# Six border steps moved from the end to the front of each edge aggregation of a graph network

**Profile.** One profiled execution on the slowest core, in us unless ns is written; L12 is line 12 of the kernel. 1 busy time (PEld: TensorE's weight loads), 2 busy tenths in 40 slices (PEclk: granted clock), 3 DMA queues, 4 the chain that ended last, 5 costly groups with the idle time before them and its releaser, 6 DMA issues. The chain is left out here.

```text
span 6585.0 us, 91321 instructions
## 1 busy us (share of the span) xinstructions
PE 4899.5 (74%) x22060; PEld 3601.8 (55%) x22061; DVE 4371.6 (66%) x8953; ACT 1839.1 (28%) x5180; POOL 3473.7 (53%) x3669
## 2 busy tenths in 40 slices
PE   1456766777767774699767777777887868999999
PEld 1345555555555552499534444455555546666665
DVE  8987887878878888733566666667667666333333
ACT  7322322322322322244310000012222216333333
POOL 0117777777777775155157777777777743000000
PEclk8678888888888886799888888887778768999999
DMA  1012222222222222322555555555555533000001
GB/s 59 16 38 62 56 57 58 56 57 58 57 57 56 58 57 61 109 70 70 155 144 138 140 138 139 140 141 147 147 149 147 146 107 77 5 5 10 5 5 39
DMA packets 383750, 532.66 MB, mean 81 GB/s; under 512 B 123359, under 2 KB 244214, under 8 KB 383478
## 3 DMA queue, kind: packets, MB, share of 16 engines
q0 software_dynamic: 139648, 299.92, 19.1%
q1 hardware_dynamic: 243958, 231.21, 11.8%
HBM read 473.88 MB, written 56.96 MB: 81 GB/s over the span
## 5 line engine op out<-in xcount | busy, mean ns | idle before, releaser
L877 POOL DMA_INDIRECT got<-table,st_idx x3232 | 3075.4, 952 | 1012.2 <-issue 903.7
L955 PE MATMUL ps_sum<-weighted,hot 128*128 128x260 f32 x6464 | 1853.0, 445 | 178.0 <-DVE acc L1027 173.4
L955 PEld LDWEIGHTS ps_sum<-weighted,hot 128*128 128x128 f32 x6464 | 1387.3, 225 | 594.0 <-DVE acc L1027 264.2
L1027 DVE TENSOR_TENSOR acc<-acc,ps_sum 128x260 f32 x1664 | 705.9, 424 | 745.8 <-PE ps_sum L955 609.4
L940 PE MATMUL ps_score<-score_split,hot_t 128*128 x3232 | 246.3, 184 | 978.9 <-DVE z L1007 952.3
L1019 DVE TENSOR_TENSOR weighted<-got,ps_weight 128x2048 f32<-128x2048 f32 x404 | 921.3, 2280 | 4.3 <-ACT weighted L915 0.8
L940 PEld LDWEIGHTS ps_score<-score_split,hot_t 128*128 128x128 bf16 x3232 | 190.7, 100 | 1160.6 <-issue 1142.0
L912 ACT ACTIVATE ps_weight<-z 128x32 f32<-128x32 f32 x404 | 81.2, 201 | 2655.7 <-DVE z L1007 2655.7
L3056 DVE SCALAR_TENSOR_TENSOR x_res<-ps_yf,comb,x_res 128x256 f32 x392 | 189.6, 484 | 637.9 <-PE ps_yf L2964 637.9
L978 DVE TENSOR_TENSOR hot<-ps_score,row_loc 128x1024 f32<-128x1024 f32 x404 | 491.6, 1217 | 3.5
L2944 PE MATMUL ps_hf<-acc,ws_f 128*128 (+2 forms) x896 | 348.0, 542 | 6.3 <-ACTq L2991 6.3
(11 more groups left out here) (531 smaller groups left out, 7362.4 us busy)
## 6 DMA issues: line engine op xcount, KB each, us to landing
spread<-row_list SPq DMA_DIRECT2D x404, 256.0 KB
got<-table,st_idx POOLq DMA_INDIRECT x3232, 2.8
gate_xin<-ball_rows SPq DMA_DIRECT2D x98, 128.0 KB, 2.3
got_y_e<-y_rows SPq DMA_DIRECT2D x10, 896.0 KB
table<-row_e SPq DMA_DIRECT2D x50, 130.0 KB, 3.1
ball_rows<-xt SPq DMA_DIRECT2D x10, 640.0 KB, 4.7
mix_xin<-ball_rows SPq DMA_DIRECT2D x49, 128.0 KB, 2.0
xn_rows<-xs_m SPq DMA_DIRECT2D x49, 128.0 KB, 1.7
```

Of the source, the lines that this page charges most:

```text
L877: pool.indirect_dma_start(got[:, r, k, :], None, table, bass.IndirectOffsetOnAxis(ap=st_idx[:, r, k:k + 1], axis=0))\
L955: last = nc.tensor.matmul(ps_g[:, p % 2, 0:AW], hot[:, r % 2, k, :], weighted[:, r % 2, k, :], start=(k == n * p), stop=(k == n * p + n - 1))
L1027: nc.vector.tensor_tensor(acc[:, ds(b * AW, AW)], acc[:, ds(b * AW, AW)], ps_g[:, p % 2, 0:AW], ALU.add).then_inc(added, 1)
```

**Timings so far.**

| | us |
|---|---|
| time, median of 3 runs (6582.39 to 6586.98) | 6582.67 |
| the profiled execution's own time | 6586.9 |
| its span in the trace | 6585.0 |
| VectorE busy | 4371.6 (66%) |
| TensorE matmul busy | 4899.5 (74%) |
| GpSimd busy | 3473.7 (53%) |
| of that the gathers (L877), 3232 instructions | 3075.4 |

**Computes.**

```python
# layer 0: 64-wide features shared by 4 heads; row = src, col = dst of an edge
hW = h @ W + b;  s = hW @ a_src.T;  d = hW @ a_dst.T
e = leaky_relu(s[row, head] + d[col, head], 0.2)
ex = exp(e - segment_max(e, row)[row])
alpha = ex / segment_sum(ex, row)[row]
out[:, head] = segment_sum(alpha[:, None] * hW[col], row)      # 6250 segments
# layer 1: the same form, with 4 heads of 64 features of their own
e = exp(e - max(e, axis=0))
h_new = segment_sum(Wh_j * (e / (segment_sum(e, row)[row] + 1e-15)), row) + Wh
```

**Change tried.** The border steps become steps 0 to 5 of a pass, and the pair steps 6 to 201. The sort stage puts the 48 border tiles into places 0 to 47 of its lists and the pair tiles behind them. The first group of the list then holds the border tiles, so the groups are turned and stored in the order 1, 2, 3, 0, and the group that waits for the second half of the listing has four times 128 tiles instead of 80 tiles. Turn 1 of the second pass, which now holds two border steps and two pair steps, is written out instead of standing in the loop.

```diff
-STEPS = PAIR_STEPS + SINGLES // KT
+SINGLE_STEPS = SINGLES // KT
+STEPS = PAIR_STEPS + SINGLE_STEPS
 LISTS = ((0, 4), (4, 8), (8, 12), (12, 13))
+LIST_ORDER = (1, 2, 3, 0)
...
-                for c, (g0, g1) in enumerate(LISTS):
-                    pe.wait_ge(listed, 1 if g1 * P <= 2 * PAIRS else 2)
+                for c in LIST_ORDER:
+                    g0, g1 = LISTS[c]
+                    pe.wait_ge(listed, 1 if g0 * P >= SINGLES else 2)
...
-                        link(nc.vector.tensor_copy(g.pair_block[:, :], block_of[0:1, :]))
+                        nc.vector.tensor_copy(g.pair_block[:, SINGLES:ENTRIES], block_of[0:1, 0:PAIRS])
+                        link(nc.vector.tensor_copy(g.pair_block[:, 0:SINGLES], block_of[0:1, PAIRS:ENTRIES]))
...
-                list_edges(0, 2 * PAIRS, of[:, 0:2 * PAIRS], other[:, 0:2 * PAIRS], block_of[:, 0:PAIRS])
+                list_edges(SINGLES, TILES, of[:, 0:2 * PAIRS], other[:, 0:2 * PAIRS], block_of[:, 0:PAIRS])
...
-                list_edges(2 * PAIRS, TILES, of[:, 2 * PAIRS:TILES], other[:, 2 * PAIRS:TILES], None)
+                list_edges(0, SINGLES, of[:, 2 * PAIRS:TILES], other[:, 2 * PAIRS:TILES], None)
...
         def entries(i):
-            return KT // 2 if not isinstance(i, int) or i < PAIR_STEPS else KT
+            return KT // 2 if not isinstance(i, int) or i >= SINGLE_STEPS else KT
         def first_entry(i):
-            if not isinstance(i, int) or i < PAIR_STEPS:
-                return i * (KT // 2)
-            return PAIRS + (i - PAIR_STEPS) * KT
+            if not isinstance(i, int) or i >= SINGLE_STEPS:
+                return i * (KT // 2) + SINGLE_STEPS * (KT // 2)
+            return i * KT
...
-    spans = ((1, OUT_AT - 1, "keys"), (OUT_AT - 1, OUT_AT, "last keys"),
+    spans = ((1, 2, "keys"), (2, OUT_AT - 1, "keys"), (OUT_AT - 1, OUT_AT, "last keys"),
```

More of the change, by code:

```diff
@@ L35 @@
 SORTED = -(-EJ // P) * P
-assert SINGLES % KT == 0 and PAIR_STEPS % STEP_RING == 0
+assert SINGLES % KT == 0 and PAIR_STEPS % STEP_RING == 0 and STEP_RING < SINGLE_STEPS <= 2 * STEP_RING
 D = 256
@@ L490, in _ @@
                 guest.spill(sp)
-                for c, (g0, g1) in enumerate(LISTS):
-                    sp.wait_ge(list_kept, c + 1)
+                for n, c in enumerate(LIST_ORDER):
+                    g0, g1 = LISTS[c]
+                    sp.wait_ge(list_kept, n + 1)
                     rows = min(P, TILES - g0 * P)
@@ L547, in _ @@
                     nc.scalar.copy(to, ps[:, c, 0:(g1 - g0) * P]).then_inc(key_kept, 1)
-                for c, (g0, g1) in enumerate(LISTS):
+                for n, c in enumerate(LIST_ORDER):
+                    g0, g1 = LISTS[c]
                     rows = min(P, TILES - g0 * P)
-                    act.wait_ge(list_turned, c + 1)
+                    act.wait_ge(list_turned, n + 1)
                     nc.scalar.copy(rows_t[0:rows, g0:g1, :], ps[0:rows, c, 0:(g1 - g0) * P].rearrange("p (q n) -> p q n", n=P)).then_inc(list_kept, 1)
```

**Outcome.** The edit saved 0.51% of the run time.

The changed kernel takes 6548.89 us in the median of five runs (6545.86 to 6556.9) against 6582.67 us of five runs of the kernel before: a ratio of 0.9949, 95% interval 0.9936 to 0.9963, or 33.8 us less. The run that was profiled took 6545.86 us, with a span of 6544.0 us. It is the fastest of its five, and the profiled run of before is one of the two slowest of its five, so the traces differ by 41.0 us, more than the medians do.

What follows compares the result with a forecast made beforehand. The prediction took GpSimd's gathers to set the pace within a pass, with VectorE's lag exposed at the ends. It summed 6582.7 - 10 - 21 + 1.5 = 6553 us, range 6541 to 6566.

Steps and rivals of the forecast that it cites:

- The gathers set the pace: Within a pass: GpSimd issues 1,616 gathers back to back, about 1.25 us each and 10.0 us a step, setting the pace.
- The border steps' extra sums lay open at the end: End of a pass: nothing hides VectorE's lag from slower border steps; 22 and 39 us pass after the data land.
- The size: Ends of both passes: with a pair step last, 12 and 18 us remain after landing, a gain of 10 and 21.
- the ends: Behind the last landing of each pass: moving border steps away saves 10 us in the first, 21 in the second.
- some lag left from the guest: End of a pass with a pair step last: VectorE still lags about 2 us in the first pass, 8 in the second.
- the last landings: End of each pass, kernel before: the last gathered rows land near 2530 and 5369 us.
- 10 us from landing to the last add without lag: Last pair step of a pass: 3 us from landing to scaling, then 7 us for its scaling and four sums.
- The front: Start of a pass: six border steps put VectorE about 19 us behind; the ring's some 40 us keeps gathers from stalling.
- The counter-case: Start of either pass: lag empties the ring, gathers stop nearly 19 us, about 6591 us in all; chance of slower 0.03.
- The sort's tail: Sort stage ahead of the passes: its longer tail adds an estimated 1.5 us.

**Why the prediction was right, and which terms were mis-sized.**

It forecast 6553 us, from 6541 to 6566; 6548.89 us were measured.

**The gathers set the pace: right.** It said that GpSimd issues gathers back to back and that nothing ahead of the last one decides. The gathers of the two passes took 2032.3 and 2025.3 us before and 2035.9 and 2023.5 us after the change. The Trainium skill, Perfetto Trace Analysis, section "DMA Instruction — SWDGE (GPSIMD)", says that the profiled end of such an instruction is the end of descriptor generation, not of the data movement; the trace agrees, with 0.94 us an instruction and 2.5 to 2.8 us from the start of the issue to landing, so the data of a step are dated by the landing.

**The border steps' extra sums lay open at the end: right, and the main cause.** It said that nothing hides VectorE's lag in the border steps, the steps with eight sums instead of four, once the gathers are over. The last add came 25.6 and 43.3 us after the last gather; now it comes 12.6 and 12.9 us after it, 43.4 us less in the profiled runs, more than the whole difference of 41.0. With the border steps left last and only their sums cut from eight to four, the old kernel took 6546.2 us and its tails were 12.5 and 13.6 us. Neither the place, nor the list, nor the guest is needed to explain the gain. TensorE's clock rose along with it, and its share is not told apart; an estimate from the granted clock (0.67 before, 0.85 with the sums cut) gives it about 10 of the 30 us that the second tail lost when only the sums were cut.

**The size: too small, by the lag left over.** The prediction allowed 10 and 21 us for the ends, the profiled runs show 13.0 and 30.4. The step that was mis-sized is "some lag left from the guest: about 2 us in the first pass, 8 in the second" (the guest is the mixer's work, done between the steps). These lines show VectorE scoring, in the second pass: the first border step and the last step before, then step 191 and step 200 of 202 after.

```profile
5328.70 0.44 DVE L996 TENSOR_REDUCE row_score<-ps_score 128x96 f32<-128x288 f32 x1
...
5392.56 0.45 DVE L996 TENSOR_REDUCE row_score<-ps_score 128x96 f32<-128x288 f32 x1
...
5267.10 0.45 DVE L1002 TENSOR_REDUCE row_score<-ps_score 128x96 f32<-128x288 f32 x1
...
5349.10 0.45 DVE L1002 TENSOR_REDUCE row_score<-ps_score 128x96 f32<-128x288 f32 x1
```

By the median landing the data of these steps were there at 5317.9, 5367.9, 5258.5 and 5348.7 us. So before the change VectorE was 24.7 us behind at the last step, and 10.8 us of that stood already at the first border step. The forecast kept 8 us of it; the pair steps of the changed kernel worked such a lag off, from 8.6 us at step 191 to 0.4 at step 200. That holds for the profiled run. In the traces of three variants with the border steps first (their sums cut to four, their matmuls doubled, their scaling doubled) 3.1 to 5.3 us of lag were left at the end of the second pass, and its tail was 15.5 to 17.8 us; nothing was left in the first pass beyond 1.3 us. The prediction also dated the last landings 1 us late: counted from the start of the issue they are at 2528.8 and 5367.9 us, not 2530 and 5369. The other terms fit: 10 us from landing to the last add without lag, measured 10.1 in both passes.

**The front: right that the gathers do not stop, and near the edge.** The prediction set six times 3.2 us of lag, 19 us, against a ring of four slots that lets the gathers run four steps ahead. At the worst step VectorE was 14.1 us behind in the first pass and 18.6 us in the second, and GpSimd kept its usual gap of 0.30 us. Halving the front's sums moved the time to 6543.4 us, 5 us less and inside the spread of the runs. But the closest gather started only 3.6 us after the scaling that it needs, and 0.84 us is the distance where a gather really waits: little room was left. With 2.3 us more of VectorE work in each border step GpSimd did stop, for 3.4 us in that trace, and the medians rose by 11.6 us at the front and 19.8 us at the end, which the spread of the runs doesn't tell apart. The counter-case, a ring that runs dry for 19 us in each pass, did not come.

**The sort's tail: small, as said.** 1.5 us were forecast. In the profiled runs the first gather starts 1.2 us later, 0.84 us of which is there already in the key transposes ahead of the changed list. Over all traces the first gather starts at 492.8 to 494.2 us with the old order of the list and at 494.1 to 495.2 us with the new, so the term is about 1 us and hardly more than the spread.

**What stays open, and what was luck.** The medians differ by 33.8 us and the traces by 41.0; the runs of the changed kernel spread over 11 us, and only the fastest has a trace. The ends gave 12 us more in the traces than forecast, and yet the median is only 4 us from the forecast: that it came so close is in part luck, since where the slower runs lose time is not shown. A lag left at the end of the second pass, as in the three variants, is a candidate, not shown.

**What to carry to other kernels.**

In a loop fed by a producer that runs at a fixed pace through a ring, steps in which the consumer is slower cost little or nothing while the ring holds and later, lighter steps can work the lag off, and lie open when they stand last. So put the heavy steps where the producer can run ahead and light steps follow, and date the end by two rows: when the last data land, and when the last consumer ends. Check the ring's slack against the lag: here a lag of up to 18.6 us stopped no gather, with 2.8 us to spare, and 2.3 us more a step did stop some. And read a releaser in a timeline with the program beside it: only the first gather of a step waits for a scaling, so the distance to that scaling tells the slack, and not the name beside a gap (in the changed kernel's trace the gather at 3405.45 us bears the scaling's name, with the usual gap of 0.30 us, and is in the middle of a step).

**What the runs showed of the hardware.**

With the 96 matmuls of the border sums issued twice at the end of the passes (two instructions each in the trace, with a median of 641 ns at the end of the second pass), the kernel took 4.6 us more, not the 20 to 58 expected: over these steps the granted clock rose from 0.67 to 0.91 of its full rate, and in the first pass's from 0.70 to 0.93. The clock's two levels show in single matmuls of one shape: the median is 383 ns where most run at the fast one (granted clock 0.91) and 641 where most run at the slow (0.67), and the extremes are 382 and 802 ns. The Trainium skill, TensorE: Matmul & The Clock Gate, section "What's actually happening", says that the clock is set by how busy TensorE has been of late; this trace agrees, as the steps with the denser matmuls ran at the higher clock (276 matmuls in 80 us at 0.91, 171 in 78 us at 0.67). Adding work is thus a poor test of what TensorE's work costs, where its clock isn't full.
